# Second LayerNorm's moments moved from token order to sorted expert blocks, pads written by SyncE, two VectorE tasks of time mixing given to ScalarE

**Trace summary.** How to read it: one execution, slowest core, us unless ns; L and a number is a source line. 1 busy time by engine, 2 the same in 40 slices (tenths; PEclk the granted TensorE clock), 3 DMA queues, 4 the chain that set the end, 5 groups by cost and what they waited for, 6 DMA issues and landing times. The chain is left out here.

```text
span 3851.5 us, 65668 instructions
## 1 busy us (share of the span) xinstructions
PE 3183.1 (83%) x18091; PEld 2248.2 (58%) x18091; DVE 2751.5 (71%) x7513; ACT 1768.4 (46%) x3749; POOL 471.4 (12%) x616
## 2 busy tenths in 40 slices
PE   4999999879999996999999649146579999974870
PEld 3666666456666664777777526134357777754550
DVE  5777777666777776777777626779967777756557
ACT  2333333344333332777777426311147777762452
POOL 0000000000000001000000344100010000006340
PEclk8999999899999998999999569678789999985885
DMA  4333333003333331100000112100011000011212
GB/s 126 114 109 115 110 112 110 2 0 117 114 110 114 108 117 45 22 21 21 21 21 20 47 56 61 56 3 0 0 24 22 21 21 21 21 33 46 63 60 71
DMA packets 190340, 219.43 MB, mean 57 GB/s; under 512 B 36395, under 2 KB 115955, under 8 KB 190195
## 3 DMA queue, kind: packets, MB, share of 16 engines
q1 hardware_dynamic: 174754, 196.15, 17.6%
q0 software_dynamic: 13312, 20.25, 1.5%
q10 hardware_dynamic: 2128, 1.37, 0.2%
HBM read 165.40 MB, written 26.00 MB: 50 GB/s over the span
## 5 line engine op out<-in xcount | busy, mean ns | idle before, releaser
L452 ACT ACTIVATE silu_f<-pg_f 128x512 f32<-128x512 f32 x512 | 306.4, 598 | 727.1 <-PE pg_f L387 726.6
L478 DVE TENSOR_TENSOR gated_f<-silu_f,pu_f 128x512 f32<-128x512 f32 x512 | 350.6, 685 | 278.3 <-PE pu_f L387 197.9
L436 PE MATMUL po_f<-hid_f,wd 128*128 128x512 f32 x1024 | 523.8, 593 | 0.9 <-DVE hid_f L486 0.7
L1275 DVE TENSOR_REDUCE nmax_g1a<-p_g1a 128x2 f32<-128x512 f32 x512 | 343.6, 687 | 85.9 <-PE p_g1a L1063 81.5
L1275 DVE TENSOR_REDUCE nmax_g2a<-p_g2a 128x2 f32<-128x512 f32 x512 | 343.5, 687 | 85.6 <-PE p_g2a L1063 81.0
L486 DVE TENSOR_TENSOR hid_f<-gated_f,wide_f 128x512 f32<-128x512 f32 x512 | 354.6, 693 | 42.3 <-DVE biased_f L535 7.7
L385 PE MATMUL pg_f<-xTh_f,wgh 128*128 128x512 f32 x512 | 367.9, 719 | 0.0
L1204 ACT ACTIVATE probs_g2a<-p_g2a 128x512 f32<-128x512 f32 x512 | 292.5, 598 | 129.6 <-PE p_g2a L1053 125.7
L1204 ACT ACTIVATE probs_g1a<-p_g1a 128x512 f32<-128x512 f32 x512 | 292.3, 598 | 128.2 <-PE p_g1a L1053 124.3
L1053 PE MATMUL p_g2a<-qD_g2a,kT_g2a 128*128 128x512 f32 x512 | 242.5, 475 | 6.1 <-ACT probs_g2a L1204 1.1
L1053 PE MATMUL p_g1a<-qD_g1a,kT_g1a 128*128 128x512 f32 x512 | 242.6, 475 | 5.7 <-ACT probs_g1a L1204 1.4
(11 more groups left out here) (527 smaller groups left out, 6678.3 us busy)
## 6 DMA issues: line engine op xcount, KB each, us to landing
wide_f<-wrow_f SPq DMA_DIRECT2D x1024, 128.0 KB, 2.9
qD_g1a<-qT_g1a SPq DMA_DIRECT2D x256, 48.0 KB
qD_g2a<-qT_g2a SPq DMA_DIRECT2D x256, 48.0 KB
xb_g1e<-moe_sorted SPq DMA_DIRECT2D x72, 66.0 KB, 1.8
xb_g2e<-moe_sorted SPq DMA_DIRECT2D x72, 66.0 KB, 1.8
yg_g1e<-moe_result SPq DMA_DIRECT2D x8, 512.0 KB, 4.0
yg_g2e<-moe_result SPq DMA_DIRECT2D x8, 512.0 KB, 4.1
out_dram<-X SPq DMA_DIRECT2D x1, 4096.0 KB, 15.9
```

The costliest lines, as they stand in the source:

```text
L436: pe.matmul(po[:], K.wd[:, p, :], hid[p % HB][:], start=(p == 0), stop=(p == pairs - 1)).then_inc(s["down_done"], 1)
L452: act.activation(silu[p % 2][:], pg[p % 2][:], ACT.Silu).then_inc(s["silu_done"], 1)
L478: v.tensor_tensor(gated[p % 2][:], silu[p % 2][:], pu[p % 2][:], ALU.mult).then_inc(s["gated_done"], 1)
L1275: v.tensor_reduce(nmax[:, :, h], p1[h % 2][:], AX.X, ALU.max, negate=True).then_inc(s["nmax_done"], 1)
```

**Timings so far.**

| what | number |
|---|---|
| time, median of 3 runs (lowest, highest) | 3852.84 us (3851.68, 3858.32) |
| profiled execution: time, span | 3853.45 us, 3851.5 us |
| TensorE, VectorE, ScalarE, GpSimd busy, whole span | 83%, 71%, 46%, 12% |
| 3650 to 3700 us (block loop of g2e): TensorE, VectorE, ScalarE, GpSimd busy of 50 us | 50.00, 35.06, 34.17, 24.93; granted clock 1.00 |
| 3550 to 3600 us (start of its block loop): TensorE busy of 50 us, granted clock | 19.23, 0.52 |
| 3750 to 3800 us (its last stretch): VectorE, ScalarE busy of 50 us | 47.09, 15.37; granted clock 0.50 |
| 2800 to 2850 us (after time mixing): TensorE busy of 50 us, granted clock | 36.37, 0.77 |
| one round of the last stretch, by the chain of waits: scale L1778, add L1781 | 1.12, 1.14 us |
| 6 statistics L1785; 6 normalisations L1636 | 1.16 us; 2.32 us |
| time mixing, 2600 to 2700 us, 13 rounds: TensorE's idle time before L807, ended by ScalarE's xs_r | 32.0 us |

**Task.**

```python
def time_mixing(x):                         # x is normalised, xx is x of the token before
    k, v, r = (x * m + xx * (1 - m)) @ W.T  # for each of three m and W
    kc = exp(minimum(k, 60)); kv = kc * v
    out = sigmoid(r) * (dconv(kv) / (dconv(kc) + 1e-8))   # dconv: decaying sum over earlier tokens
    return out @ Wo.T

def expert_layer(xr):                       # xr = LN(src + attn) * n1_g + n1_b
    top_v, top_i = top_k(xr @ moe_gate_w + moe_gate_b, 2)
    wts = softmax(top_v)
    chosen = max(top_i)                     # one of 8 experts for a token
    h = gelu(LN(xr @ w1[chosen] + b1) * ln_g + ln_b)
    sel = (h @ w2[chosen] + b2) * res_scale[chosen] + xr
    return LN(xr + sel * sum(wts)) * n2_g + n2_b
```

**Change tried.** In the expert stage, the weight of each token (e + 1) / (e + 1) is formed group by group and stored in the token's row before it is scattered. The block loop forms x + weight * sel, its moments and their rsqrt in one pass with the moments of the hidden layer, one step later than the output was read before, and stores scale and shift beside the row (130 columns instead of 128). The last stretch has ScalarE normalise from these. SyncE writes the pad rows. In time mixing, ScalarE normalises xn and adds 1e-8 to den into a tile of its own.

```diff
@@ time mixing, ScalarE
             def body(t, par, prev, cur, nxt, pre):
+                if pre:
+                    after(act, s["xn_turned"], t + 2)
+                    for j in range(R):
+                        i = (t + 2) * R + j
+                        m = act.activation(xn[:, j, :], K.X[:, i, :], ACT.Identity, bias=nmean[:, i, :], scale=K.rstd[:, i, :])
+                    m.then_inc(s["xn_ready"], 1)
+                if cur:
+                    act.wait_ge(s["den_ready"], t + 1)
+                    after(act, s["o_ready"], t)
+                    act.activation(denk[:], den[:], ACT.Identity, bias=keps[:]).then_inc(s["denk_ready"], 1)
@@ time mixing, VectorE
-                if pre:
-                    after(v, s["xn_turned"], t + 2)
-                    for j in range(R):
-                        i = (t + 2) * R + j
-                        m = v.tensor_scalar(xn[:, j, :], K.X[:, i, :], K.mean[:, i, :], K.rstd[:, i, :],
-                                            ALU.subtract, ALU.mult)
-                    m.then_inc(s["xn_ready"], 1)
...
-                    v.tensor_scalar(den[:], den[:], KEPS, None, ALU.add)
...
-                    ch.step(v.reciprocal(inv[:], den[:]))
+                    v.wait_ge(s["denk_ready"], t + 1)
+                    ch.step(v.reciprocal(inv[:], denk[:]))
@@ expert stage, GpSimd and SyncE
-            pool.wait_ge(s["pad_ready"], 1)
-            for e in range(E):
-                pool.indirect_dma_start(W.sorted, bass.IndirectOffsetOnAxis(pad_idx[:, e:e + 1].bitcast(U32), 0),
-                                        W.pad_row[:, e, :], None).then_inc(s["scattered"], 16)
...
+            sp.wait_ge(s["pad_ready"], 1)
+            for e in range(E):
+                at = sp.value_load(pad_idx[0:1, e:e + 1], min_val=0, max_val=E * W.region + E * P - P)
+                sp.dma_start(W.sorted[bass.ds(at, P), :], W.pad_row[:, e, :]).then_inc(s["padded"], 16)
             sp.wait_ge(s["plan_ready"], 1)
+            sp.wait_ge(s["padded"], 16 * E)
@@ expert stage, TensorE
             def second(k):
                 pe.wait_ge(s["gl_ready"], k + 1)
-                after(pe, s["y_ready"], k)
+                after(pe, s["py_read"], k)
@@ expert stage, VectorE, the weights (called before place(u))
+            def weight(u):
...
+                v.wait_ge(s["ev_ready"], u + 1)
+                wch.step(v.tensor_scalar(den[:, tok], ev[:, tok], 1.0, None, ALU.add))
+                wch.step(v.reciprocal(den[:, tok], den[:, tok]))
...
+                wch.step(v.scalar_tensor_tensor(Y[:, tok, D + 1], ev[:, tok], 1.0, den[:, tok], ALU.add, ALU.mult))
@@ expert stage, VectorE, the block loop
-            for k in range(-1, n2 + 2):
-                if 0 <= k < n2:
-                    hch.begin(k)
+            for k in range(n2 + 3):
+                hch.begin(k)
+                j = k - 3
+                if j >= 0:
+                    zch.begin(j)
+                    if j >= YB:
+                        v.wait_ge(s[f"y_out{j % YB}"], 16 * Q * (j // YB))
+                    v.wait_ge(s["y_done"], j + 1)
+                    for q in range(Q):
+                        m = v.scalar_tensor_tensor(zt[:, q, :], py[:, q, :], par[:, 4, j * Q + q:j * Q + q + 1],
+                                                   xb[j % XB][:, q, 0:D], ALU.mult, ALU.add)
+                    m.then_inc(s["py_read"], 1)
+                    v.wait_ge(s["py_read"], j + 1)
+                    for q in range(Q):
+                        m = v.scalar_tensor_tensor(yb[j % YB][:, q, 0:D], zt[:, q, :], xb[j % XB][:, q, D + 1:D + 2],
+                                                   xb[j % XB][:, q, 0:D], ALU.mult, ALU.add)
+                    zch.step(m)
+                    for q in range(Q):
+                        m = v.bn_stats(st[:, Q + q, :], yb[j % YB][:, q, 0:D])
+                if k < n2:
                     for q in range(Q):
                         if q % 2 == 0:
                             v.wait_ge(s["h_done"], (k * Q + q) // 2 + 1)
                         m = v.bn_stats(st[:, q, :], ph[k % 2][:, q, :])
-                    hch.step(m)
-                    moments(v, hch.step, F, [st[:, :, i:i + 1] for i in range(6)], mean[:], var[:], tt[:])
-                    rsqrt(v, hch.step, rstd[k % 2][:], var[:], tt[:])
...
-                if k >= 2:
-                    j = k - 2
...
-                        m = v.scalar_tensor_tensor(yb[j % YB][:, q, :], py[:, q, :], par[:, 4, j * Q + q:j * Q + q + 1],
-                                                   xb[j % XB][:, q, 0:D], ALU.mult, ALU.add)
-                    m.then_inc(s["y_ready"], 1)
+                hch.step(m)
+                both_moments(v, hch.step, [st[:, :, i:i + 1] for i in range(6)], mean[:], var[:], tt[:], ((F, slice(0, Q)), (D, slice(Q, 2 * Q))))
+                r = rstd[k % 2]
+                rsqrt(v, hch.step, r[:], var[:], tt[:])
...
+                if j >= 0:
+                    v.tensor_copy(yb[j % YB][:, :, D:D + 1], r[:, Q:2 * Q, :])
+                    zch.step(v.scalar_tensor_tensor(yb[j % YB][:, :, D + 1:D + 2], mean[:, Q:2 * Q, :], -1.0, r[:, Q:2 * Q, :],
+                                                    ALU.mult, ALU.mult))
+                    zch.end()
+                    v.sem_inc(s["y_ready"], 1)
+                hch.end()
@@ expert stage, the last stretch: VectorE's combine (weighted sum, bn_stats, moments, rsqrt) is gone
             for u in range(n3 + 1):
-                other = write(u - 1) if u >= 1 else None
                 if u < n3:
-                    combine(u, other)
-                for _ in other or ():
-                    pass
+                    scale(u)
+                if u >= 1:
+                    new_stats(u - 1)
+                if u < n3:
+                    add(u)
```

More of the change, by code:

```diff
@@ L20 @@
 TOKEN_ROW = D + 4
+RESULT_ROW = D + 2
 def after(eng, sem, count):
@@ L111 @@
 MOMENT_STEPS = 3
+def both_moments(v, step, st, mean, var, t, parts):
+    v.tensor_tensor(mean, st[1], st[4], ALU.add)
+    v.tensor_tensor(t, st[1], st[4], ALU.subtract)
+    step(v.tensor_tensor(var, st[2], st[5], ALU.add))
+    v.scalar_tensor_tensor(t, t, 0.25, t, ALU.mult, ALU.mult)
+    v.tensor_scalar(mean, mean, 0.5, None, ALU.mult)
+    for n, f in parts:
+        m = v.tensor_scalar(var[:, f], var[:, f], 1.0 / n, EPS, ALU.mult, ALU.add)
+    step(m)
+    step(v.tensor_tensor(var, var, t, ALU.add))
 class Core:
@@ L771, in rwkv @@
         den, num, inv = sb("den", [P, seq]), sb("num", [P, seq]), sb("inv", [P, seq])
+        denk, keps, nmean = sb("denk", [P, seq]), sb("keps", [P, 1]), sb("nmean", [P, K.tiles, 1])
         pkv = [ps(f"pkv{i}", [P, 2, seq]) for i in range(2)]
@@ L776, in rwkv @@
             "w_mixed", "proj_done", "kmin_ready", "kc_ready", "th_ready", "chain", "kv_ready", "o_ready", "out_done",
-            "x_written", "turn")))
+            "x_written", "turn", "shift_set", "den_ready", "denk_ready")))
         block = c.enter_context(nc.Block())
@@ L833, in _ @@
             act.copy(wT[:], pw[:]).then_inc(s["w_ready"], 1)
+            act.wait_ge(s["shift_set"], 2)
             def body(t, par, prev, cur, nxt, pre):
+                if pre:
[8 more added lines that the diff above has]
+                    act.activation(denk[:], den[:], ACT.Identity, bias=keps[:]).then_inc(s["denk_ready"], 1)
                 if nxt:
@@ L850, in _ @@
         def _(v):
+            v.memset(keps[:], KEPS).then_inc(s["shift_set"], 1)
+            v.scalar_tensor_tensor(nmean[:], K.mean[:], -1.0, K.rstd[:], ALU.mult, ALU.mult).then_inc(s["shift_set"], 1)
             for i in range(2):
@@ L881, in body @@
                     v.wait_ge(s["kv_ready"], t + 1)
-                    v.scalar_tensor_tensor(den[:], kc[par][:], first[:], sk[:, 0:seq], ALU.mult, ALU.add)
+                    after(v, s["denk_ready"], t)
+                    v.scalar_tensor_tensor(den[:], kc[par][:], first[:], sk[:, 0:seq], ALU.mult, ALU.add).then_inc(s["den_ready"], 1)
                     ch.step(v.tensor_tensor_scan(skv[:, 1:seq + 1], decays[:], kv[:], 0.0, ALU.mult, ALU.add))
@@ L1365, in __init__ @@
         self.sorted = nc.dram_tensor("moe_sorted", (E * self.region + E * P, TOKEN_ROW), F32).ap()
-        self.result = nc.dram_tensor("moe_result", (tiles * P + 2 * E * P, D), F32).ap()
+        self.result = nc.dram_tensor("moe_result", (tiles * P + 2 * E * P, RESULT_ROW), F32).ap()
 def l1_experts(nc, K, Y, T, W, name):
@@ L1404, in l1_experts @@
         pos, pad_idx = sb("pos", [P, tiles], I32), sb("pad_idx", [P, E], I32)
-        dv, ev, den, wsum = (sb(k, [P, tiles]) for k in ("dv", "ev", "den", "wsum"))
+        dv, ev, den = (sb(k, [P, tiles]) for k in ("dv", "ev", "den"))
         over, need, upto = sb("over", [P, E, tiles]), sb("need", [P, E]), sb("upto", [P, E])
@@ L1415, in l1_experts @@
         gl = [sb(f"gl{i}", [P, FC, Q * P]) for i in range(2)]
[L1416 to L1419, removed]
+        zt = sb("zt", [P, Q, D])
```

(76 more changed lines are left out.)

**Forecast.** Bounds: GpSimd for pads, VectorE for last stretch and time mixing, TensorE then VectorE for block loops. Each expert stage gains 10 + 44 - 14 - 11 = 29 us; 3852.8 - 58 - 29 = 3766 us, range 3732 to 3812.

**Outcome.** The edit saved 2.5% of the run time.

| | before | changed |
|---|---|---|
| time, median of 4 runs (lowest, highest), us | 3853.49 (3851.68, 3858.32) | 3758.61 (3752.30, 3761.83) |
| ratio, 95% interval | | 0.9747 (0.9735 to 0.9758) |
| span of the profiled execution, us | 3851.5 | 3753.5 |
| TensorE, VectorE busy, whole span | 83%, 71% | 85%, 73% |

What follows compares the result with a forecast made beforehand.

Steps and rivals of the forecast that it cites:

- Last stretch: End of each expert stage: a round of eight tiles falls from 9.65 to 4.2 us; minus 44 us a stage.
- Block loop cadence: Expert stages' block loops: VectorE, at about 8.6 us a step, becomes the limit over TensorE's 7.87; plus 14 us.
- End of the block loop: Expert stages: one block's moments and two rounds without new input stand behind TensorE; plus about 11 us a stage.
- Pads: Expert stages' scatters: SyncE writes the eight pads meanwhile, taking 1.27 us each off GpSimd's chain; minus 10 us a stage.
- Time mixing: Time mixing stage: always-busy VectorE loses two normalisations and one add, 1.1 us a round, 0.9 counted; minus 29 us.
- The way to a slower kernel: Block loops: TensorE, no longer full, gets the lower clock; 60 to 70 us more a stage, about 3890 us; chance 0.05.

**Why the prediction was right.**

The measured gain is 95 us (3853.5 to 3758.6), and the prediction said 87 (3766 us), from five terms. Below, g1e and g2e are the first and the second expert stage, and stretches are read from the traces of one execution of each kernel. The main cause of the outcome is one thing: the second LayerNorm's weighted sum, statistics, moments and rsqrt stood in a stretch where VectorE was the only limit, 9.65 us a round of eight tiles. They now stand in a loop where VectorE idled behind TensorE. The last stretch fell from 83.5 to 35.8 us in each expert stage, 96 us for both, and the loops grew by only 32. With the statistics, moments and rsqrt alone left out of the kernel before, the stretch took 52.0 us and the kernel 3790 instead of 3851, with no wait of VectorE for ScalarE in it, which shows that VectorE's instructions bound it.

- Last stretch, predicted 44 us a stage, measured 48. Right in mechanism, a little short: a round shrank to 3.82 us where 4.2 was forecast, as VectorE leaves no gaps there, and the way from the load to the first add to X shrank too, from 16.6 to 8.5 us.
- Block loop cadence, predicted plus 14 us a stage from a VectorE step of 8.6 us. The step became 8.33 us, and the mechanism is shown: with the four statistics left out the distance from first to last output matmul fell by 8.1 and 7.5 us, to TensorE's cadence. The excess over TensorE's 7.87 was 0.46 instead of 0.75, so the cadence cost about 8 us. The sum over VectorE's instructions was off by 3%; the small difference of two large terms was forecast at 1.6 times its size.
- End of the block loop, where work stands behind TensorE's last matmul, predicted plus 11 us a stage. In g2e the last scatter started 5.8 us after the last matmul's start before (3739.1 to 3744.9) and 11.6 us after (3683.0 to 3694.6), so about 6. Loop and end together cost 18.1 and 13.7 us, 16 on average for the 25 of the prediction. The stages differ by a term that the forecast did not have, TensorE's clock in the last steps: before the change g1e ran them at a higher clock (0.88 from 2415 to 2435 us) than g2e (0.65 from 3720 to 3745 us); after it both were at 0.50 to 0.56 there. Of the loops' 32 us, 16 are then the cadence, 11 the ends and about 4 this clock.
- Pads (the pad rows behind the eight regions, written by SyncE instead of GpSimd), predicted 10 us a stage. With the pads on GpSimd again 10.5 us a stage came back, so the term is right. But the stretch before the loop shrank by only 6.5 us, and neither of the two costs in between was foreseen: one token scatter in each of five groups became 0.65 us longer, 3.3 us in all, and the first scatter starts 0.7 us later behind the first normalisation (25.5 us for 24.8), as the new instructions for the weights stand in front of it.
- Time mixing, predicted 29 us, measured 20 to 21. This is the term that was mis-sized. I took the two normalisations at 2 x 0.30 us busy, added 2.9 / 13 = 0.22 us of idle before them and 0.28 for the addition, 1.1 us a round, of which I counted 0.9. From start to start the two occupy 0.51 us (2650.07 to 2650.58), as the busy times of neighbours overlap in the trace; the addition is 0.20 by the same measure. That makes 0.71 us. The idle time before the first instruction shrank by 0.13 us a round (1.3 us in 100 us now stand before the first scan), but a new pause of 0.20 us before kmin, where it was 0.04, took that back; its cause stays open. A round went from 7.50 to 6.82 us, 0.69 by the unrounded values. With the addition alone back on VectorE the stage was 5.9 us longer, 0.19 a round.
- The way to a slower kernel, TensorE losing its clock in the block loops for 60 to 70 us a stage, did not happen in the loops: from 3550 to 3650 us TensorE was busy 98.27 of 100 us and its granted clock was 1.00, the 2.4 GHz level. (By the forecast's own numbers a whole loop at half speed would cost more, (15 - 8.6) x 18 = 115 us a stage, so that price held for about half of a loop.) At the loops' end it did: TensorE now stands idle 4.03 us (g1e) and 4.21 us (g2e) before its last two steps, where it had stood idle 2.17, and runs them at 0.50, the 1.2 GHz level. In g2e most of them ran so before too; in g1e this is the 4 us above.

The Trainium skill, "TensorE: Matmul & The Clock Gate" (Part 1), says that activity releases the throttle. By that, the loop keeps the full clock as long as TensorE stays active, and the trace agrees: 1.00 while it was busy 98.27 of 100 us, then 0.56 and 0.50 in g2e's last steps, where it was busy 9.55 of 15.00 us and less.

That the total came out within 8 us is partly luck, since the errors cancelled. Against the forecast the loops cost 18 us less and the last stretches gained 8 more, while time mixing gained 8 less and the pads' stretch 7 less: 11 us together, the difference between the forecast of 87 and the 98 by which the spans differ.

**What to carry to other kernels.**

When one engine is the only limit of a short stretch and idles behind another engine in a longer loop, count the move as two prices: the whole start-to-start time that leaves the first place, and only what exceeds the idle time in the second. Here 48 us left and 16 came back, per stage. A loop step that is nearly balanced must be priced from start-to-start distances to within a few per cent, as the excess is a small difference, and the work behind the last step, which the loop used to hide, is a term of its own. Small instructions (here of four or eight numbers a partition) cost by their number, not their width, so doing the moments of two norms in one pass of twice the width is almost free (3.21 us for 19 instructions against 3.11 for 18).

**What the runs showed of the hardware.**

GpSimd's indirect scatters stretch when they start inside a wide VectorE instruction (128 x 1024 elements) with two SBUF operands: in the changed kernel 1.7 to 1.8 us for 0.97, five times a stage, 3.3 us more than before, although neither engine waits for the other by a semaphore. The Trainium skill, "GPSIMD Engine Reference" (1. Specifications), says that GpSimd's SBUF interfaces are shared with VectorE and contended by instructions with two SBUF inputs. The trace agrees: the instructions in which the long scatters start have two such inputs. How much is lost depends on where in the VectorE instruction the scatter starts (0.1 us when it started 1.0 us in, 0.75 when it started 0.34 us in, 1.05 when it started 0.07 us in), and so a few short instructions elsewhere on VectorE can change it. In both traces and both stages it is the same sum: each of the 28 scatters that start inside such an instruction, which lasts 1.22 us, ends 0.97 us after a point 1.08 to 1.20 us into it, as if it began only when that one was nearly through. A scatter that is already running when a wide instruction starts loses nothing: 0.97 us beside the one that starts at 3438.00 us, 0.03 us after it.

The small steps of the rsqrt, of 0.17 us each, start 0.20 us apart where each is followed by a wait for it, and instructions of the same length 0.08 us apart without one, at the end of the same chain:

```profile
3590.08 0.17 DVE L96 TENSOR_TENSOR tt_g2e<-tt_g2e,var_g2e 128x8 f32<-128x8 f32 x1
...
3590.28 0.17 DVE L97 SCALAR_TENSOR_TENSOR rstd_g2e<-tt_g2e,rstd_g2e 128x8 f32<-128x8 f32 x1
...
3591.68 0.16 DVE L1800 SCALAR_TENSOR_TENSOR nmr_g2e<-mean_g2e,rstd_g2e 128x4 f32<-128x4 f32 x1
3591.76 0.17 DVE L1802 COPY yb_g2e<-rstd_g2e 128x4 f32<-128x4 f32 x1
3591.84 0.16 DVE L1803 SCALAR_TENSOR_TENSOR yb_g2e<-mean_g2e,rstd_g2e 128x4 f32<-128x4 f32 x1
```

(changed kernel, timeline, start us and us). This is why nineteen small instructions on four or eight numbers a partition take 3.2 us, while four weighted sums of 128 x 128 elements take 1.13.
